# One step of eight in which ScalarE copies the transposed probabilities out before it rounds the next pair's

### What is the reference?

```python
q, k = rope(rmsnorm(q)), rope(rmsnorm(k))
kc = k_cache[block_table].reshape(bsz, 512, HK, D)     # v_cache likewise
k_all, v_all = concat([kc, k], 1), concat([vc, v], 1)  # each repeated for 4 query heads
scores = einsum('bqhd,bkhd->bhqk', q, k_all) * SCALE   # masked by the cached length
probs = softmax(scores)
o = einsum('bhqk,bkhd->bqhd', probs, v_all)
return einsum('bse,de->bsd', o.reshape(...), Wo)
```

### What does the change do?

In step 3 of every row tile ScalarE's `pt_evac(m, 3)` stands ahead of `prob_hi(m + 1, 4)`; in the other seven steps it stays behind. No instruction is added or taken away, and the other engines' programs are the same.

```diff
                     if not (first and j == 0):
                         o_evac(n if j > 0 else n - 1, m - 1, (j - 1) % J)
+                    if j == 3:
+                        pt_evac(m, j)
                     if not (last and j == J - 1):
                         prob_hi(m + 1, j + 1)
-                    pt_evac(m, j)
+                    if j != 3:
+                        pt_evac(m, j)
                     if not (last and j >= J - 3):
                         kt_evac(m + 3, j + 3)
```

### Where does the old version spend its time?

The page is one execution under the profiler, slowest core; times in us unless marked ns, Lnnn a source line. Parts: engine busy times, 40 slices in busy tenths (PEclk is TensorE's granted clock), DMA queues, the critical chain, the costliest instruction groups (busy, mean ns, idle before and its releaser), DMA issues. The chain is left out here.

```text
span 2999.0 us, 86195 instructions
## 1 busy us (share of the span) xinstructions
PE 2710.9 (90%) x27500; PEld 1828.3 (61%) x27500; DVE 2099.8 (70%) x5517; ACT 2090.1 (70%) x5577; POOL 1226.5 (41%) x1737
## 2 busy tenths in 40 slices
PE   1778787799999999899999998999999899999997
PEld 1344443366666666566666666666666666666663
DVE  5666666577777777677777776777777677777764
ACT  4545545377777777677777776777777677777762
POOL 4010100244455555355544444444455445555422
PEclk7899898899999999999999999999999999999998
DMA  5546545633333343333333433333334333333324
GB/s 179 189 138 203 168 164 189 231 106 126 115 116 125 120 159 127 130 121 125 117 128 115 157 128 131 115 120 125 115 116 168 132 116 122 123 123 122 118 85 137
DMA packets 116658, 408.20 MB, mean 136 GB/s; under 512 B 16338, under 2 KB 41234, under 8 KB 83090
## 3 DMA queue, kind: packets, MB, share of 16 engines
q0 software_dynamic: 38720, 273.17, 26.6%
q1 hardware_dynamic: 77906, 134.63, 13.6%
HBM read 352.17 MB, written 47.19 MB: 133 GB/s over the span
## 5 line engine op out<-in xcount | busy, mean ns | idle before, releaser
L1171 DVE SCALAR_TENSOR_TENSOR PH<-SS,st,PH 128x544 f16<-128x544 f32 x512 | 474.0, 926 | 1.3 <-ACT PH L1105 1.2
L1158 DVE COPY SS<-SN 128x32 f32<-128x32 f32 x512 | 177.1, 346 | 420.9 <-PE bank L100 399.9
L98 PE MATMUL bank<-PT,KV 128*128 128x128 f16 x2048 | 372.4, 220 | 83.5 <-ACT PT L1112 60.4
L1105 ACT ACTIVATE PH<-SS,st 128x544 f16<-128x544 f32 x512 | 382.6, 747 | 81.2 <-DVE st L1167 81.1
L1063 ACT ACTIVATE SS<-SS,st 128x544 f32<-128x544 f32 x512 | 388.8, 759 | 0.1
L1159 DVE CUSTOM_DVE_ANT_0 SS<-bank,MK,mnew 128x512 f32<-128x512 f32 x512 | 380.6, 743 | 0.3 <-issue 0.3
L1111 ACT ACTIVATE PT<-bank 128x512 f32<-128x512 f32 x512 | 303.2, 592 | 101.2 <-PE bank L1319 101.0
L100 PE MATMUL bank<-PT,KV 128*128 128x128 f16 x2048 | 371.0, 220 | 0.0
L99 PE MATMUL bank<-PT,KV 128*128 128x128 f16 x2048 | 371.0, 220 | 0.0
L1318 PEld LDWEIGHTS bank<-ident,PH 128*128 128x128 f16 x4096 | 294.2, 98 | 125.0 <-issue 3.8
L1318 PE MATMUL bank<-ident,PH 128*128 128x128 f16 x4096 | 342.8, 220 | 1.5 <-DVE PH L1171 1.5
(11 more groups left out here) (279 smaller groups left out, 7607.2 us busy)
## 6 DMA issues: line engine op xcount, KB each, us to landing
bg_raw<-in_bulk SPq DMA_DIRECT2D x75, 512.0 KB, 4.1
w_split<-bg_split SPq DMA_DIRECT2D x80, 256.0 KB
W<-w_split SPq DMA_DIRECT2D x40, 512.0 KB, 6.4
kv_split<-bg_split SPq DMA_DIRECT2D x128, 128.0 KB
VN<-VH SPq DMA_DIRECT2D x256, 32.0 KB, 1.8
YT<-in_x SPq DMA_DIRECT2D x5, 1024.0 KB, 6.3
x_rows<-X SPq DMA_DIRECT2D x4, 1024.0 KB, 4.3
KV<-kv_split,ic POOLq DMA_INDIRECT x256, 5.9
```

The lines of the kernel that those rows point to most:

```text
L98: pe.matmul(psum, left(0), right(0), start=first, stop=False, skip_group_check=True)
L1105: act.activation(PH[:, j % 2, 0, :], SS[:, j % 2, :], ACT.Copy, scale=st[:, j % 2, 4:5]).then_inc(s["ph_hi"], 1)
L1171: dve.scalar_tensor_tensor(PH[:, j % 2, 1, :], SS[:, j % 2, :], st[:, j % 2, 4:5], PH[:, j % 2, 0, :], ALU.mult, ALU.subtract).then_inc(s[ ...
```

### What were the times without the change?

| What | Value |
|---|---|
| median of three runs | 2998.46 us |
| profiled execution: its time, its span | 3000.74 us, 2999.0 us |
| TensorE busy (matmuls) | 2710.9 us, 90% |
| VectorE busy | 2099.8 us, 70% |
| ScalarE busy | 2090.1 us, 70% |
| GpSimd busy | 1226.5 us, 41% |
| TensorE idle until PT is copied (L1112), 500 to 2900 us | 58.9 us in 132 waits |
| ScalarE idle ahead of PH until VectorE's reciprocal (L1167), 700 to 2800 us | 71.7 us in 229 waits |
| VectorE idle of 0.1 us or more recorded between 2000.68 and 2007.17 us | none |

### Faster or slower?

Change in run time: +1.0%.

The changed kernel took 3029.28 us (median of five runs, 3028.07 to 3029.74) against 2998.46 us before: 30.8 us more, a ratio of 1.010 (95% interval 1.0086 to 1.0114). Spread over 64 row tiles that is 0.48 us a tile.

The account below looks back on a forecast made before the run. The prediction took TensorE as the bound: 0.17 us net in each of 64 tiles, 11 us, and perhaps as much again from VectorE at later steps. It forecast 3014 us, between 2990 and 3032.

Parts of the forecast that it names:

- the gain: Step 3, TensorE: copy of transposed probabilities begins up to 0.33 us sooner, so weighing 3 begins near 2002.03.
- the path of the loss: ScalarE's rounding of pair 4 and VectorE's subtraction about 0.95 us later; VectorE's reciprocal, then rounding of pair 5, late to 2005.30.
- the forecast's own wait: Step 4, TensorE: weighing 4 not before 2006.76, 1.46 us behind rounding of pair 5; 0.17 us net per tile, 11 us.
- later steps may add as much again: VectorE arriving late at later steps may add as much again as the 11 us of weighing 4.
- The way to the other side: VectorE makes up most of its delay by step 4; TensorE keeps 0.3 us in 64 tiles, about 2979 us; faster: 0.18.

### Why was the prediction right in its direction and too small?

TensorE multiplies the values with the probabilities of one pair at a time; weighing 3 and weighing 4 are these products for pairs 3 and 4 of a row tile. The forecast was 3014 us, between 2990 and 3032; measured was 3029.3 us, against 2998.5 before.

**Main cause, shown.** Putting the copies of the probabilities ahead of the rounding of pair 4 made the rounding begin about 1 us later. VectorE can't subtract before the rounding, and stood idle for 0.94 us in every row tile. All that it does next came about 1.1 us late, and TensorE met it in its next step, where its write-out (the output projection of the row tile before) began 0.55 us later. With VectorE's rope moved into the gap, and ScalarE's changed order kept, TensorE's stretch from the new keys' transposes to their scores fell from 11.36 to 10.90 us (before: 10.81), and the kernel took 3001.8 us instead of 3029.3, though on another chip. On that chip a kernel that keeps the gap, and takes only the new keys sooner behind it, took 3020.3 us.

**Right: the gain, and the path of the loss.** The forecast had weighing 3 begin up to 0.33 us sooner; it was 0.30 us. It had the rounding of pair 4, and VectorE's subtraction behind it, 0.95 us late; both were about 1.0 us late, measured from the transposes ahead of them. It had the rounding of pair 5 late by as much, for VectorE's reciprocal; it was 1.1 us late. And it said that TensorE would pay within one step.

**Wrong: which wait ends last.** The forecast took the copies of pair 4 as what binds, with weighing 4 net 0.17 us later, 11 us in all. TensorE was stopped sooner: the write-out waits for VectorE to empty the PSUM bank of the new keys, and began 0.55 us later behind the transposes of pair 4. That the keys' subtraction stood in VectorE's delayed chain was seen; that TensorE waits for it two pieces of work ahead of weighing 4 was not. With VectorE's subtraction of the keys moved ahead of its rope, this wait vanished, and the forecast's own wait came out: weighing 4 began 1.45 us behind the rounding of pair 5, where the forecast had 1.46, and 0.30 us later than before (5.40 us behind the new keys' transposes, before 5.10). So that term was under-sized too, 0.30 for 0.17, since the rounding of pair 5 was 1.1 us late and not 0.95.

**Missing: the keys' copy.** ScalarE's copy of the transposed cached keys stands behind the late rounding, and in the tile shown it ended at 2021.73, 0.06 us ahead of the scores of pair 6, which TensorE takes right behind weighing 3. These scores began 0.27 us later behind weighing 3 than before, nearly the whole 0.30 that the change won.

**Wrong: later steps may add as much again.** They added nothing. From weighing 4 to the new keys' scores TensorE took 2012.30 - 2006.59 = 5.71 us before and 2031.45 - 2025.75 = 5.70 after; the first of these rows, of the kernel before, is

```profile
2012.30 0.18 PE L98 MATMUL bank<-KN,QT 128*128 128x32 f16 x1
```

The forecast of 3014 us was 15 us short because the loss up to weighing 4 was 0.55 us a tile, and not 0.17, or 0.34 with the same again. That the total came within the stated range owes something to luck: the allowance for later steps stood in for a wait that the forecast did not have.

**The way to the other side came in part, and too late.** It had VectorE make up most of its delay, since its subtraction of pair 5 was unusually placed against GpSimd. That subtraction did fall, from 1.86 us in the kernel before to 0.77, while the small copy ahead of it rose from 0.18 to 0.89; VectorE before, then after:

```profile
2005.31 1.86 DVE L1171 SCALAR_TENSOR_TENSOR PH<-SS,st,PH 128x544 f16<-128x544 f32 x1
```

```profile
2024.05 0.89 DVE L1161 COPY SS<-SN 128x32 f32<-128x32 f32 x1
...
2025.72 0.77 DVE L1174 SCALAR_TENSOR_TENSOR PH<-SS,st,PH 128x544 f16<-128x544 f32 x1
```

But this lies behind the keys' subtraction, for which TensorE had already waited. Ahead of that, VectorE had no gap in which to make anything up.

### What carries over to other kernels?

When two pieces of work on one engine are swapped, the one that goes back needs as much care as the one that goes forward: list everything that waits for it, through the other engines, until the bottleneck meets it. Look there for waits on buffers (a PSUM bank that another engine must empty) as well as for data, in the order in which the bottleneck engine comes to them, since the first one met sets the price. If the swap is wanted anyway, look for work of the starved engine that can be put into its new gap: here that returned 0.46 of the 0.55 us a tile.

### What did the runs show of the hardware?

In these traces VectorE's subtraction and GpSimd's multiplication of the query rows (both read and write SBUF) do not overlap freely, and which begins first decides which of them is lengthened. In the kernel before, an ordinary tile on GpSimd, where VectorE had begun at 2001.68:

```profile
2001.93 1.43 POOL L992 TENSOR_TENSOR TQ<-TQ,rstd 128x512 f32<-128x512 f32 x1
```

and one of the four other tiles, VectorE and GpSimd:

```profile
1117.74 1.52 DVE L1171 SCALAR_TENSOR_TENSOR PH<-SS,st,PH 128x544 f16<-128x544 f32 x1
```

```profile
1117.64 1.04 POOL L992 TENSOR_TENSOR TQ<-TQ,rstd 128x512 f32<-128x512 f32 x1
```

When VectorE begins 0.25 us ahead it takes 0.78 us and GpSimd 1.43; when it begins 0.10 us behind it takes 1.52 and GpSimd 1.04; when it begins 0.74 us behind, as in most tiles of the changed kernel, it takes 0.88 and GpSimd 1.04. The Trainium skill, SBUF — State Buffer, section "SBUF: two separate sides", says that the two engines share a pair of ports as an exclusive lock, also for a VectorE operation with two SBUF inputs, and that whichever begins first has it for its whole instruction. These rows agree in the main: the later of the two lost 0.39 of the 0.53 us that the other still ran, or 0.74 of 0.94. The recorded starts don't settle every case: in the trace of the kernel before with the keys taken first, VectorE's small copy begins at 2017.33, 0.21 us ahead of GpSimd's addition, and still ends with it, 1.54 us on, where it takes 0.18 us elsewhere. This kernel's start times lie within some tenths of a microsecond of such a meeting, and its tiles take either course, which was worth 0.39 us a tile, with no change to its program.
